# Turning TensorE's loop by one product in a recurrent block with a feed-forward layer

### Which function is being tuned?

```python
u  = einsum('bsd,nd->bsn', x, Wi) + bi
sp = einsum('bsd,nd->bsn', x, Ws) + bs
def step(state, inp):
    u_t, sp_t = inp
    state = tanh(state @ A.T + u_t @ B.T) + sp_t
    return state, state @ C.T
ys = scan(step, zeros, (u, sp))
x = layernorm(x + ys @ Wo.T + bo)
gate, up = x @ wg.T, x @ wu.T          # wg, wu, wd: int weights / 127, hidden 384
x = layernorm(x + (silu(gate) * up) @ wd.T)
```

### What does the change do?

`mix_x` leaves the end of a block and becomes the first product of the next one. In a round, TensorE's program had: ..., step 15, `mix_x`, branch, step 0, `mix_h`. It now has: ..., step 15, branch, `mix_x`, step 0, `mix_h`. The products and their order stay. The `mix_x` of the last even block stands behind the loop.

```diff
             def period(k, parity, down_job=True):
+                mix_x(1 - parity)
                 for i in range(STEPS):
                     chain_step(k, i, parity)
...
                     if i == 14:
                         mix_bias(parity)
-                    if i == 15:
-                        mix_x(parity)
...
                 if i == 14:
                     pe.wait_ge(folded, 6)
                     mix_bias(0)
-                if i == 15:
-                    mix_x(0)
 
             period(1, 1, down_job=False)
             period(2, 0)
...
+            mix_x(0)
             x_last = x_blk[:, 1, BATCH:BATCH + BLK]
```

### What did one profiled run look like?

One profiled execution on the slowest core, in us unless ns is written; L12 is line 12 of the kernel. 1 busy time (PEld: TensorE's weight loads), 2 busy tenths in 40 slices (PEclk: granted clock), 3 DMA queues, 4 the chain that ended last, 5 costly groups with the idle time before them and its releaser, 6 DMA issues.

```text
span 290.6 us, 20784 instructions
## 1 busy us (share of the span) xinstructions
PE 261.4 (90%) x8644; PEld 127.8 (44%) x8644; DVE 185.4 (64%) x840; ACT 109.5 (38%) x614; POOL 14.5 (5%) x54
## 2 busy tenths in 40 slices
PE   8899999999999999999999989999989999989995
PEld 5344444444444444444444444444444444444455
DVE  2356666676666676666676666676666676667644
ACT  2333334333333433333433333433333343343342
POOL 3000000000000000000000000000000000000022
PEclk9999999999999999999999999999999999999999
DMA  2310000240000000000000000000000000000000
GB/s 75 101 41 6 12 14 11 54 182 0 9 9 9 9 9 0 9 9 9 9 9 0 9 9 9 9 9 0 9 9 9 9 9 0 9 9 9 9 14 23
DMA packets 6355, 5.44 MB, mean 19 GB/s; under 512 B 705, under 2 KB 5954, under 8 KB 6210
## 3 DMA queue, kind: packets, MB, share of 16 engines
q1 hardware_dynamic: 5906, 4.98, 5.5%
q10 hardware_dynamic: 432, 0.20, 0.2%
HBM read 3.08 MB, written 2.10 MB: 18 GB/s over the span
## 4 chain that ended last, share of the span: by engine, by line
PE 60%; ACT 28%; issue 10%; DVE 0%; POOL 0%; POOLq 0%
ACT h L338 28%; PE pre_odd L395 26%; PE pre_even L395 26%; PE gate_ps L395 5%; PE warm_ps L395 1%; PE down_ps L395 1%; PE up_ps L395 0%; PE mix_even L425 0%; POOL root L314 0%; POOLq L951 0%; PE up_ps L432 0%; PE mix_even L395 0%; PE pre_odd L432 0%; PE warm_ps L432 0%; PE mix_odd L395 0%
## 5 line engine op out<-in xcount | busy, mean ns | idle before, releaser
L338 ACT ACTIVATE h<-pre_odd 128x8 f32<-128x8 f32 x260 | 46.1, 177 | 88.0 <-PE pre_odd L395 88.0
L338 ACT ACTIVATE h<-pre_even 128x8 f32<-128x8 f32 x251 | 44.5, 177 | 84.8 <-PE pre_even L395 84.8
L395 PE MATMUL pre_odd<-h,wc 128*32 128x8 f32 x2080 | 64.7, 187 | 12.7
L395 PEld LDWEIGHTS pre_odd<-h,wc 128*32 128x32 f32 x2080 | 41.2, 108 | 78.9 <-ACT h L338 76.8
L395 PE MATMUL pre_even<-h,wc 128*32 128x8 f32 x2008 | 62.4, 187 | 12.6
L395 PEld LDWEIGHTS pre_even<-h,wc 128*32 128x32 f32 x2008 | 39.5, 108 | 77.7 <-ACT h L338 76.1
L395 PE MATMUL up_ps<-x_T,wgu 128*32 128x128 f32 x744 | 37.7, 274 | 0.0
L395 PE MATMUL down_ps<-wd,hid 128*32 128x128 f32 x744 | 37.3, 274 | 0.0
L395 PE MATMUL gate_ps<-x_T,wgu 128*32 128x128 f32 x744 | 29.4, 274 | 0.0
L773 DVE SCALAR_TENSOR_TENSOR gt<-th,gate_ps 128x384 f32<-128x384 f32 x31 | 17.2, 554 | 16.4 <-ACT th L343 16.3
L343 ACT ACTIVATE th<-gate_ps 128x128 f32<-128x128 f32 x93 | 25.3, 272 | 0.0
(11 more groups left out here) (153 smaller groups left out, 261.3 us busy)
## 6 DMA issues: line engine op xcount, KB each, us to landing
out<-y SPq DMA_DIRECT2D x32, 64.0 KB, 1.6
x_sb<-x_t SPq DMA_DIRECT2D x1, 1536.0 KB, 6.5
wgu_int<-w_gate_up SPq DMA_DIRECT2D x1, 384.0 KB, 3.1
x_sb<-x_t SPq DMA_DIRECT2D x1, 256.0 KB, 2.9
wd_int<-w_down SPq DMA_DIRECT2D x1, 192.0 KB, 2.4
wc<-w_chain SPq DMA_DIRECT2D x2, 64.0 KB, 2.4
wo<-w_out SPq DMA_DIRECT2D x1, 128.0 KB
x_sb<-x_t SPq DMA_DIRECT2D x1, 128.0 KB, 2.8
```

The lines of the kernel that those rows point to most:

```text
L338: nc.scalar.activation(h[:, parity, i * BATCH:(i + 1) * BATCH], z(k, i, parity), TANH).then_inc(h_ready, 1)
L395: last = nc.tensor.matmul(out[c:c + COLS, :], lhsT[:, c:c + COLS], rhs, start=start, stop=stop, skip_group_check=True)
```

### What were the times without the change?

| | |
|---|---|
| median of 3 runs | 291.79 us (291.66 to 291.9) |
| the profiled execution | 291.88 us |
| its span | 290.6 us |
| granted TensorE clock | 0.998 |
| TensorE busy | 261.4 us, 90% |
| VectorE busy | 185.4 us, 64% |
| ScalarE busy | 109.5 us, 38% |
| chain that ended last | TensorE 60%, ScalarE 28%, issue 10% |

### What happened to the run time?

The kernel now needs 0.8% more time.

The changed kernel takes 294.06 us (median of 6; 293.99 to 294.59), the kernel before 291.83 us beside it. The ratio is 1.008, 95% interval 1.0071 to 1.009: slower by 2.23 us. The profiled span went from 290.6 to 292.8 us, with a granted clock of 0.999. TensorE's busy time stayed (260.9 us), and so did the traffic of the instruction queue (14 packets, 0.23 MB).

A forecast was written before the change was run, and what follows sets the result against it. The recurrent chain was taken to bind the kernel; about 15 x 0.12 = 1.8 us of loss at the loop's entry and 14 rounds gave 293.6 us. The forecast was 293.3 us, range 291.4 to 294.8 us.

The forecast's parts named there:

- the chain binds and only the branch's place matters: Recurrent steps, 0.54 us apart, bind the kernel where the change acts; arithmetic and TensorE's product order stay, only the branch moves.
- today's turn is nearly too long for its cover: At the loop's branch before the change, a turn estimated at 0.3 to 0.4 us is only just done unseen.
- The cover: Time after mix_x's loads, before the next step, in which the old turn can pass unseen: some 0.38 us.
- the two turns called late: Old turns with gaps read as 0.56 us (152.47 to 153.03) and 0.58 us (117.53 to 118.11).
- some 0.2 us of lateness is free: In the gap between steps, a filler of 0.41 us could start some 0.2 us late for nothing.
- 15 rounds lose 0.12 us each, 1.8 us in all: At the loop's entry and 14 rounds, about 0.12 us each is lost, about 1.8 us together.
- the sum of 293.6 us: The kernel time that the prediction gave after its loss of about 1.8 us.
- The recorded forecast, 293.3 us: The predicted time of the whole changed kernel, with 291.4 to 294.8 us as the range.
- What could be won: The old turns' lateness of 0.01 to 0.04 us, over 14 rounds 0.14 to 0.56 us at most.
- step 0 queues behind mix_x: Behind the moved branch mix_x opens late and step 0 waits behind it; with a 0.35 us turn, 0.15 us stays per round.
- the turn might be hidden by work queued ahead in either place: Rival at TensorE's branch: short turn or queued work keeps mix_x on time; 291.5 us, chance of within 0.2% 0.36.
- VectorE has slack: VectorE and GpSimd get their input later by the delay per round, and have slack for it.

### Why was the prediction right, and where its sizes were off?

The main cause: with the branch moved ahead of mix_x, each of the 13 taken turns of TensorE's loop shows before mix_x. The weight loads of mix_x start 0.43 us behind those of step 15 of the recurrence instead of 0.06; mix_x is still in TensorE when step 0 is due, so step 0's tanh, and all steps behind it, come 0.18 us late at each turn. With this one product left out and the branch where the change put it, the kernel took 291.65 us, against 294.06 with it and 291.77 before. The branch alone is free; the product between it and the chain's next step is what pays.

**That the chain binds and only the branch's place matters: right.** The products, their order and TensorE's busy time (261.4 and 260.9 us) stayed, and the 2.23 us lie at the turns: the gaps between chain steps there hold 2.40 us too much after and 0.16 us before.

**That today's turn is nearly too long for its cover, so that it takes 0.3 to 0.4 us: right, on thinner evidence than it was given.** The cover was put at 0.38 us. By the rows that it was read from it is 0.33: the step's gap of 0.54 us, less the 0.05 us by which the loads of mix_x start later, less the 0.16 us that they take. One of the two turns called late was not late: its 0.56 us is from the starts of the products, and between the weight loads it is 0.55 us (152.47 to 153.02), as at most turns:

```profile
152.47 0.16 PEld L395 LDWEIGHTS pre_even<-h,wc 128*32 128x32 f32 x8 [0.32 <-ACT h L338]
...
153.02 0.16 PEld L395 LDWEIGHTS pre_odd<-h,wc 128*32 128x32 f32 x8 [0.33 <-ACT h L338]
```

The other was late (0.58 us), and of all 13 turns four were late, by 0.01 to 0.04 us. After the change the turn is seen directly: the loads of mix_x start 0.37 us later than before. The Trainium skill, in "Advanced Engine Details and Errata", Control Flow Timing, gives about 108 ns for a compare-and-branch; the delay in this trace is more than three times that, and it covers everything between the last product ahead of the branch and the first one behind it.

**That some 0.2 us of lateness is free: right.** It was read from a gap that holds two products. 0.37 us late cost 0.18 us, so 0.19 were free. At the loop's entry mix_x was 0.1 us late and at its exit 0.17, and neither cost anything.

**That 15 rounds lose 0.12 us each, 1.8 us in all: too small in size, too large in count.** The loss is 0.18 us a turn, less 0.01 that the old turns had lost, at 13 turns: 2.2 us. The entry and the fall out of the loop were counted and cost nothing. The two errors worked against each other, and that the sum of 293.6 us came within 0.5 us of the measured 294.06 is in part luck: 0.12 us at 13 turns would have been 1.6 us. The recorded forecast, 293.3 us, lies lower than that sum and further off. What could be won was small, as said: 0.16 us over all turns.

**That step 0 queues behind mix_x: right in effect, loose in its form.** Step 0's loads start only 0.03 us late; from them to the tanh it then takes 0.46 us instead of 0.31, because its products share TensorE with those of mix_x. Two of the four row groups slow it almost as much: with the other two put back ahead of the branch, step 0 took 0.42 us and the kernel 294.38 us, no less than the 294.06. With half of the columns of mix_x put back, step 0 took 0.34 us, but the late half opened 0.10 us later still, and the kernel took 293.64 us.

**That the turn might be hidden by work queued ahead in either place, with the time at 291.5 us: this rival fell.** TensorE ran dry at the turn (0.28 us of idle time of its weight loads, ended by "issue"). That the turns are what counts is seen in the changed kernel with half of its loop's blocks written out in the same order: six turns lost 1.15 us, the written-out openings nothing. That kernel took 294.71 us, since it also stalled once for 2.13 us.

**That VectorE has slack: true only as far as this change moves it.** mix_h kept its place behind step 0. One chain step later it would not have had the slack: with mix_h moved back by one step at each round's opening, the normalisation ended too late for the transpose that reads it, and the kernel took 298.53 us.

### What carries over to other kernels?

The instructions behind a loop's branch pay the turn, 0.37 us here. So put the branch where the next instruction has to wait longest anyway: here directly ahead of a chain step that ScalarE holds back until 0.54 us after the last one, not ahead of a filler that is wanted at once. To see whether a turn still fits under its cover, compare the gap at the turn with the gap at the same place inside the body, by the weight loads at every turn; here gaps that were 0.01 to 0.04 us too long at four of 13 turns went with a cover (0.33 us) about as long as the turn. And count only the turns that are taken.

### What was not expected of the hardware?

A longer loop body can cost far more than the turns that it saves. Rounds of four blocks instead of two took 332.85 us: TensorE stood still for some 4 us at each turn and once more for 1.2 to 1.8 us two steps behind it, and the instruction packets went from 14 (0.23 MB) to 84 (1.38 MB), while rounds of two blocks turned 13 times with no further packets. The windows count about 530 TensorE records per block, so about 1,060 and 2,110 a round. That a record is an instruction is an estimate, and the packets bear it out: 14 blocks more written out, some 7,400 records, brought 29 packets more, about 256 records for each. The Trainium skill, "Runtime: NRT & Kernel Launch", Instruction fetch mechanics, gives TensorE an instruction memory of 128 KiB, or 2048 instructions, and has a taken branch wait for a fetch if its target isn't in the current window of two pages, of 256 instructions each. The size agrees with both loops: 1,060 fit and 2,110 don't. On the window the measurement differs: 1,060 records are more than two pages, yet rounds of two blocks fetched nothing.

Writing loops out is not free either: with 14 blocks more written out, TensorE stopped once for 1.36 us in mid-block, and that block took 10.85 us instead of 8.72, with a granted clock of 0.84 there. At that place the instruction packets stand 7.15 us apart, where they otherwise stand at most 4.9 us apart, and a load of 1.5 MB lies between them.

A product of two row groups holds the next one up almost as long as one of four: 0.15 us from its loads to those of step 0 in both cases, and 0.42 and 0.46 us from there to the tanh.
